# Routing two slots sooner in a hand-scheduled cross-attention and expert kernel

## The chip, the cores and the metric

The kernel runs on one core of a Trainium2 chip. The metric is the device time of one launch in microseconds (us). The core has five engines that follow instruction streams of their own and meet at semaphores: PE (TensorE, matrix products), DVE (VectorE), ACT (ScalarE), POOL (GpSimd, which here issues the indirect DMAs) and SP (SyncE, which here issues plain DMAs).

## What is computed

`x` and `ctx` have 32 batches of 512 tokens with 512 features. The first stage adds to a token a scalar of its own and one vector that its whole batch shares; the second routes each token to the best of eight experts and adds that expert's product.

```python
x = x + (layernorm(x) @ w_dec)[:, :, None] + (ctx @ w_enc)[:, None, :] + bias
z = layernorm(x)
scores = einsum('bsh,eh->bse', z, gate_w)
chosen = argmax(scores, axis=-1)
x = x + z + einsum('bsef,bse->bsf', einsum('bsh,efh->bsef', z, expert_w), one_hot(chosen))
```

## The kernel before

There are two passes that run at the same time.

**The scoring pass** takes the 16384 tokens in 16 steps (`NS`) of 1024 tokens (two batches). Transposed copies of `ctx` and `x` come in by DMA, two pieces of 1 MB of each per step, into three buffers each. PE multiplies each piece in two chunks of 128 features: `score_ctx(s, c)` (L588) and `score(s, c)` (L618), c from 0 to 3. ACT copies the finished scores out (`copy_scores`, L499), PE transposes them (`transpose_scores`, L626), DVE takes the best expert (`choose`, from L898), PE counts the tokens per expert (`rank_tokens`, L658), and DVE works out each token's place (`find_entries`, L924 to L942). POOL then writes 128 tokens' records at a time into a queue per expert in DRAM (`enqueue`, L422, eight per step).

**The tiles' pass** takes the queues in tiles of 128 tokens of one expert: 135 tiles, in groups of eight. For a group DVE picks queues (`pick_full`, `pick_experts`, `pick_entries`, `pick_done`), SP fetches the records (`fetch_meta`, L404), and POOL gathers the rows of `x` (`gather`, L432). Then, per tile: ACT squares (L506), DVE and ACT make the norm's factors (`variances`, `stds`, `x_deltas`), DVE builds a one-hot table of batches for four tiles (`onehot_batches`, L1039) that PE transposes (`transpose_onehot`, L672), PE spreads the batch's vector over the tile (`spread_enc`, L681), DVE adds it (`mix`, L1048), ACT normalises (L528), PE transposes (`transpose_ln`, L689), ACT and DVE split the result into two halves of 16 bits (`high`, L536, and `low`, L1054), PE multiplies with the expert's weights in twelve matmuls (`multiply`, L710), DVE adds up (`finish`, L1062), and POOL scatters the rows to the output (L438).

**The order is written out by hand.** Each engine walks through the same numbered slots, and `slot(u)` emits what belongs to slot u. The constants in L43 to L47 say when: a step s stands at slot 8 s plus a stage's offset (`SCORE`, `ROUTED`, `RANKED`, `ENQUEUED`, `ROWS_AT`), a tile n at slot n plus an offset (`GATHER`, `SQUARE`, `MIX`, `NORM`, `MULTIPLY`, `FINISH`, `SCATTER`). From the ninth tile on, a slot of PE is one tile's transpose, spread and multiply plus what the scoring pass has there. The first two steps are `EARLY`: they already score two chunks per slot and are routed at 8. A slot has no fixed length, it only orders work within an engine. Inside a slot DVE does `finish`, `mix`, `low` and then `small(u)`, the short operations.

**At the start** the expert weights are loaded, bounded and split too. On ACT that is `weights_sum` (L479) and `split_high` (L485), on DVE `weights_plus` (L793), `weights_scale` (L811 to L821) and `split_low` (L825), one expert per slot from slot 16 (`WEIGHTS_AT`) on. These offsets are not part of the change. `multiply(0)` waits for all eight.

Of the kernel before, what the change touches and what calls it, by code (L numbers as in the profile page):

```python
# [18 lines left out]
TS = 8  # L19
# [20 lines left out]
W_HALF = HC * H  # L40
W_BATCH_E = E // 2

SCORE, ROUTED, RANKED, ENQUEUED, ROWS_AT = 6, 10, 11, 12, 16  # L43
EARLY = {ROUTED: 8, RANKED: 8, ENQUEUED: 9}
EARLY_STEPS = 2
WEIGHTS_AT, HOLD = 16, 18
GATHER, SQUARE, MIX, NORM, MULTIPLY, FINISH, SCATTER = 25, 28, 33, 34, 36, 37, 38  # L47
STEPS = NG + 5


# [52 lines left out]
def build(nc, x, xT, ctxT, w_T, heads, w_enc, mlp_bias, const, pay, blank, cols, out):  # L103
# [4 lines left out]
    with ExitStack() as stack:  # L108
# [197 lines left out]
        def half_at(u, offset):  # L306

            k, left = divmod(u - offset, 4)
            return k if left == 0 and 0 <= k < 2 * NG else None

        def weights_at(u, offset):

            return [e for e in range(E) if WEIGHTS_AT + e + offset == u]

        def weights_batch_at(u, offset):
            return [b for b in range(2) if WEIGHTS_AT + W_BATCH_E * (b + 1) + offset == u]

        def step_at(u, offset):

            s, left = divmod(u - offset, TS)  # L320
            return s if left == 0 and 0 <= s < NS else None

        def routing_at(u, stage):

            s, early = step_at(u, stage), step_at(u, EARLY[stage])
            if early is not None and early < EARLY_STEPS:
                return early
            return s if s is not None and s >= EARLY_STEPS else None

        def scored_at(s, c):  # L330

            return s * TS + SCORE + (c // 2 if s < EARLY_STEPS else c)

        def loads_at(u, used):

# [425 lines left out]
        def _(dve):  # L761
# [27 lines left out]
            def weights_plus(e):  # L789
                dve.wait_ge(w_in[e], 16)  # L790
                for c in range(HC):
                    here = w_stage[e][:, c * (H + P):c * (H + P) + P]
                    last = tt(here, here, table("ident"), ALU.add)  # L793
                last.then_inc(w_plus, 1)
# [91 lines left out]
            def add_rows(s):  # L886
                dve.wait_ge(enc_rowed, s + 1)
                n = min(s * TS + ROWS_AT + 1 - MIX + 1, NG * TS)
                if n > 0:
                    dve.wait_ge(enc_bcast, n)  # L890
                tt(enc_tab[:, :], enc_tab[:, :], ps_enc[:, :], ALU.add).then_inc(tab_set, 1)  # L891
# [111 lines left out]
            def pick_scales(g):  # L1003
                if g == 0:
                    dve.wait_ge(w_chain, 2 * len(W_CHAIN))
                tt(scale_t[:, :, :], chosen[:, :, :], spread(w_unscale[:, :].bitcast(FP32)), ALU.mult)\
                    .then_inc(scale, 1)
                dve.wait_ge(scale, at(SCALE, g, "scale_terms"))
                reduce(pick_scale[:, g * TS:(g + 1) * TS], scale_t[:, :, :], AX.X, ALU.add).then_inc(scale, 1)
# [55 lines left out]
            def small(u):  # L1065
                s = routing_at(u, ROUTED)
                if s is not None:
                    choose(s)
                s = routing_at(u, RANKED)
                if s is not None:  # L1070
                    find_entries(s)
                for offset, work in ((4, enc_columns), (5, enc_totals), (SCORE + 1, enc_totals_down),
                                     (8, split_enc_top), (9, split_enc_rest)):
                    s = step_at(u, offset)
                    if s is not None:
                        work(s)
                s = step_at(u, ROWS_AT + 1)
                if s is not None:
                    add_rows(s)
                for g in range(max(0, u // TS - 4), min(NG, u // TS)):  # L1080
                    picks = TS + ENQUEUED + TS * g if g > 0 else TS + EARLY[ENQUEUED]
                    for k, work in enumerate((pick_full, pick_experts, pick_entries, pick_done)):
                        if u == picks + k:
                            work(g)
                    if u == TS + ENQUEUED + TS * g + (4 if g > 0 else 7):
                        pick_scales(g)
                for offset, work in ((SQUARE + 1, onehot_batches), (SQUARE + 3, variances), (SQUARE + 4, x_deltas)):
                    k = half_at(u, offset)
                    if k is not None:
                        work(k)  # L1090
                for e in weights_at(u, 0):
                    weights_plus(e)
                for b in weights_batch_at(u, 1):
                    weights_widest(b)
                for b in weights_batch_at(u, 2):
                    weights_scale(b)
                for e in weights_at(u, W_BATCH_E + 4):
                    split_low(e)
# [59 lines left out]
```

## Time and profile before

| what | value |
|---|---|
| median of 3 runs (lowest, highest) | 657.02 us (656.28, 658.21) |
| the profiled execution's own time | 660.89 us |
| its span | 659.0 us |
| PE busy | 558.9 us, 85% |
| DVE busy | 473.0 us, 72% |
| POOL busy | 421.1 us, 64% |
| ACT busy | 341.9 us, 52% |
| mean of a square (L506), of a normalisation (L528) | 713 ns, 802 ns |
| mean of one enqueue, gather, scatter on POOL | 1035, 1059, 1019 ns |

A share of busy time is a mean over stages: the first 110 us are a ramp in which PE is mostly idle, and from there to the end PE hardly stops. A row of the timeline below begins with the time in us at which the group of instructions starts and its length in us; in brackets stands how long the engine sat idle before it and what it waited for.

### The profile page before, as it was taken

Reading aid. Unit: us, or ns where it says so; the run is one execution under the profiler, and the core shown is the slowest. Engines: PE = TensorE matmul, PEld = TensorE weight load, DVE = VectorE, ACT = ScalarE, POOL = GpSimd, SP = SyncE. Lnnn points to the kernel's source line nnn. Section 1 sums busy time; section 2 is a strip of 40 time slices with the busy share of each in tenths; the row PEclk is TensorE's granted clock in tenths of the full one; section 3 lists DMA queues with packets and bytes.
Section 4 is the critical chain, followed back from the end, with each engine's and each line's share of the span. In section 5 each row is a group of like instructions: output and inputs, shape, how many; then the busy total and the mean of one; then the engine's idle time right before and its main releaser. Section 6 shows DMA issues by size and latency. Waiting matters only on the chain.

```text
span 659.0 us, 14444 instructions
## 1 busy us (share of the span) xinstructions
PE 558.9 (85%) x3809; PEld 292.2 (44%) x3870; DVE 473.0 (72%) x1438; ACT 341.9 (52%) x671; POOL 421.1 (64%) x404
## 2 busy tenths in 40 slices
PE   4421536699999999999999999999999989999994
PEld 2210212355555555554555454545454545555551
DVE  4250599578787878787878787877777968787761
ACT  1030867356464646464655555555555656666640
POOL 4431635576767676767677777776767777757421
PEclk9655656799999999999999999999999999999997
DMA  8999885669696969696969696967645455434110
GB/s 303 354 334 335 323 318 141 185 186 303 205 321 194 304 215 303 201 317 201 321 164 338 209 305 199 318 195 257 166 163 148 128 136 169 150 125 130 62 80 13
DMA packets 59114, 145.29 MB, mean 220 GB/s; under 512 B 32796, under 2 KB 33180, under 8 KB 49824
## 3 DMA queue, kind: packets, MB, share of 16 engines
q0 software_dynamic: 25776, 67.54, 32.7%
q10 hardware_dynamic: 8064, 58.72, 26.0%
q1 hardware_dynamic: 25200, 18.11, 9.5%
q8 instruction: 38, 0.62, 0.4%
q14 instruction: 36, 0.29, 0.2%
HBM read 112.42 MB, written 35.83 MB: 225 GB/s over the span
## 4 chain that ended last, share of the span: by engine, by line
PE 59%; DVE 14%; DMA 10%; issue 8%; POOL 6%; ACT 2%; SPq 1%; POOLq 0%; ACTq 0%; DVEq 0%
PE ps_mm L710 40%; PE ps_lnT L689 6%; PE ps_x L618 4%; POOL queue L422 4%; PE ps_e L588 4%; DMA c_in<-in_ctxT 3%; DMA queue<-payload,entry 3%; DVE loT L1054 2%; DVE xb L1048 2%; DMA x_in<-in_xT 2%; PE ps_bcast L681 1%; PE ps_rows L672 1%; DMA meta<-queue 1%; DMA xb<-in_x,meta 1%; DVE oh L1039 1%
## 5 line engine op out<-in xcount | busy, mean ns | idle before, releaser
L710 PE MATMUL ps_mm<-w_all,hiT 128*128 x1080 | 323.8, 382 | 1.1
L710 PE MATMUL ps_mm<-w_all,loT 128*128 x540 | 205.4, 380 | 0.0
L536 ACT ACTIVATE hiT<-ps_lnT 128x512 f16<-128x512 f32 x135 | 80.6, 597 | 222.5 <-PE ps_lnT L689 222.1
L422 POOL DMA_INDIRECT queue<-payload,entry x128 | 132.4, 1035 | 92.4 <-DVE payload L942 58.0
L432 POOL DMA_INDIRECT xb<-in_x,meta x136 | 144.0, 1059 | 72.9 <-issue 36.1
L438 POOL DMA_INDIRECT out<-res,meta x135 | 137.6, 1019 | 64.1 <-issue 34.2
L1062 DVE SCALAR_TENSOR_TENSOR res<-ps_mm,pick_scale,xb 128x512 f32<-128x512 f32 x135 | 101.2, 750 | 100.7 <-PE ps_mm L710 100.1
L710 PEld LDWEIGHTS ps_mm<-w_all,hiT 128*128 128x128 f16 x1080 | 99.9, 98 | 126.4 <-issue 25.8
L528 ACT ACTIVATE ln<-xb,ln_bias,rstd 128x512 f32<-128x512 f32 x135 | 108.3, 802 | 0.0
L1048 DVE SCALAR_TENSOR_TENSOR xb<-xb,delta,ps_bcast 128x512 f32<-128x512 f32 x136 | 100.4, 738 | 8.9 <-PE ps_bcast L681 8.6
L506 ACT ACTIVATE junk<-xb,meta 128x512 bf16<-128x512 f32 x136 | 96.9, 713 | 11.8 <-DMA xb<-in_x,meta 11.8
L1054 DVE TENSOR_TENSOR loT<-ps_lnT,hiT 128x512 f16<-128x512 f32 x135 | 92.1, 683 | 0.3 <-ACT hiT L536 0.3
L689 PE MATMUL ps_lnT<-cst,ln 128*128 128x128 f32 x540 | 81.7, 274 | 8.6 <-ACT ln L528 8.6
L689 PEld LDWEIGHTS ps_lnT<-cst,ln 128*128 128x128 f32 x540 | 67.5, 141 | 35.8 <-ACT ln L528 10.0
L710 PEld LDWEIGHTS ps_mm<-w_all,loT 128*128 128x128 f16 x540 | 53.0, 98 | 64.2 <-issue 1.1
L588 PE MATMUL ps_e<-c_in,encw 128*32 128x256 f32 x512 | 46.4, 451 | 28.6 <-DMA c_in<-in_ctxT 28.6
L618 PE MATMUL ps_x<-x_in,gates 128*32 128x256 f32 x512 | 45.2, 436 | 7.7 <-DMA x_in<-in_xT 2.3
L588 PEld LDWEIGHTS ps_e<-c_in,encw 128*32 128x32 f32 x512 | 15.1, 122 | 42.0 <-issue 23.0
L681 PE MATMUL ps_bcast<-enc_tab,ohT 128*128 128x512 bf16 x75 | 28.7, 382 | 1.5 <-DVE enc_tab L891 1.5
L506 ACT ACTIVATION_READ_ACCUMULATOR junk<-xb,meta 128x1 f32 x136 | 25.9, 191 | 0.0
L833 DVE TENSOR_SCALAR enc_now<-ps_e,bias 128x8 f32<-128x8 f32 x16 | 3.5, 217 | 30.9 <-PE ps_e L596 30.9
L492 ACT ACTIVATE se<-ps_e 128x256 f32<-128x256 f32 x16 | 6.0, 378 | 37.3 <-PE ps_e L588 37.3
(113 smaller groups left out, 443.0 us busy)
## 6 DMA issues: line engine op xcount, KB each, us to landing
c_in<-in_ctxT ACTq DMA_DIRECT2D x28, 1024.0 KB
x_in<-in_xT ACTq DMA_DIRECT2D x28, 1024.0 KB, 8.9
w_all<-in_w_T SPq DMA_DIRECT2D x8, 1024.0 KB, 18.3
c_in<-in_ctxT SPq DMA_DIRECT2D x4, 1024.0 KB
x_in<-in_xT SPq DMA_DIRECT2D x4, 1024.0 KB, 15.6
meta<-queue SPq DMA_DIRECT2D x136, 3.0 KB
xb<-in_x,meta POOLq DMA_INDIRECT x136, 8.0
out<-res,meta POOLq DMA_INDIRECT x135
```

Source lines behind the costliest of these rows:

```text
L422: pool.indirect_dma_start(queue, bass.IndirectOffsetOnAxis(ap=entry[:, j:j + 1], axis=0), payload[:, s * TS + j, :], None, bounds_check=en ...
L432: pool.indirect_dma_start(xb[:, n % X_BUFS, :], None, x_rows, bass.IndirectOffsetOnAxis(ap=meta[:, n, 0:1].bitcast(U32), axis=0), bounds_c ...
L438: pool.indirect_dma_start(out_rows, bass.IndirectOffsetOnAxis(ap=meta[:, n, 0:1].bitcast(U32), axis=0), res[:, n % RES_BUFS, :], None, bou ...
L506: nc.scalar.activation(junk[:, n % 2, :], xb[:, n % X_BUFS, :], ACT.Square, scale=-1.0, bias=meta[:, n, W_XMEAN:W_XMEAN + 1].bitcast(FP32) ...
L528: nc.scalar.activation(ln2[:, n % 2, :], xb[:, n % X_BUFS, :], ACT.Identity, bias=ln_bias[:, n:n + 1], scale=rstd[:, 1, n:n + 1])\
L536: nc.scalar.activation(hiT[:, n % 2, :], ps_lnT[:, :], ACT.Copy).then_inc(hi_set, 1)
L588: last = nc.tensor.matmul(ps_e[ROWS * j:ROWS * (j + 1), 0:BLOCK], encw[:, c, :], c_in[:, m % IN_BUFS, c % 2, BLOCK * j:BLOCK * (j + 1)], s ...
L689: last = nc.tensor.transpose(ps_lnT[:, c * P:(c + 1) * P], ln2[:, n % 2, c * P:(c + 1) * P], ident)
L710: last = nc.tensor.matmul(ps_mm[:, n % 2, :], lhs[:, n % 2, xs], w[:, bass.ds(e, 1), here].rearrange("p a h -> p (a h)"), start=(k == 0), ...
L1048: stt(x_here, x_here, delta[:, n:n + 1], ps_bcast[:, :], ALU.add, ALU.add).then_inc(x1_set, 1)
L1054: tt(loT[:, n % 2, :], ps_lnT[:, :], hiT[:, n % 2, :], ALU.subtract).then_inc(lo_set, 1)
L1062: stt(res[:, n % RES_BUFS, :], ps_mm[:, n % 2, :], pick_scale[:, n:n + 1], xb[:, n % X_BUFS, :], ALU.mult, ALU.add).then_inc(res_set, 1)
```

## The change

The third and later steps score two chunks of `x` per slot, as the first two did, so that scoring takes slots 6 and 7 of a step and not 6 to 9. Routing, ranking, enqueuing and the adding of rows stand two slots sooner in each step. All stages of the tiles' pass stand two slots sooner as well. `pick_scales` of group 0 keeps its slot (8 + 10 + 9 = 27, before 8 + 12 + 7).

```diff
-SCORE, ROUTED, RANKED, ENQUEUED, ROWS_AT = 6, 10, 11, 12, 16
+SCORE, ROUTED, RANKED, ENQUEUED, ROWS_AT = 6, 8, 9, 10, 14
...
-GATHER, SQUARE, MIX, NORM, MULTIPLY, FINISH, SCATTER = 25, 28, 33, 34, 36, 37, 38
+GATHER, SQUARE, MIX, NORM, MULTIPLY, FINISH, SCATTER = 23, 26, 31, 32, 34, 35, 36
...
-            return s * TS + SCORE + (c // 2 if s < EARLY_STEPS else c)
+            return s * TS + SCORE + c // 2
...
-                    if u == TS + ENQUEUED + TS * g + (4 if g > 0 else 7):
+                    if u == TS + ENQUEUED + TS * g + (4 if g > 0 else 9):
```

No instruction is added or taken away; the streams of POOL and SP are the same, those of PE, ACT and DVE are in another order. Three places:

ACT in slots 23 to 26, before: the copy of step 2's scores (L499) stands behind three splits and two sums of the weights. (`w_all` holds the weights, `sx` the copied scores.)

```order
L485 ACTIVATE w_all<-w_all,w_scale 128x2048
L479 ACTIVATE w_all,w_sum<-w_all 128x2048
L485 ACTIVATE w_all<-w_all,w_scale 128x2048
L479 ACTIVATE w_all,w_sum<-w_all 128x2048
L473 DMA x_in<-in_xT 128x2048
L485 ACTIVATE w_all<-w_all,w_scale 128x2048
L499 ACTIVATE sx<-ps_x,enc_col 128x256
```

The same place now:

```order
L485 ACTIVATE w_all<-w_all,w_scale 128x2048
L479 ACTIVATE w_all,w_sum<-w_all 128x2048
L473 DMA x_in<-in_xT 128x2048
L499 ACTIVATE sx<-ps_x,enc_col 128x256
L485 ACTIVATE w_all<-w_all,w_scale 128x2048
L479 ACTIVATE w_all,w_sum<-w_all 128x2048
L473 DMA x_in<-in_xT 128x2048
L485 ACTIVATE w_all<-w_all,w_scale 128x2048
```

The copy moved ahead of two splits and one sum, and a load of `x` moved ahead with it.

DVE at the same place, before: the second `split_low` (L825; the first stands a few rows ahead), then step 2's `choose` (L898 to L913), then the scaling factors of the second half of the experts.

```order
L825 SCALAR_TENSOR_TENSOR w_all<-w_all,w_scale 128x2048
L898 TENSOR_REDUCE best<-ps_x 128x8
L900 TENSOR_TENSOR is_best<-ps_x,best 128x64
L904 COPY payload<-ps_x 128x8x4
L906 TENSOR_TENSOR key<-is_best,cst 128x64
L909 TENSOR_REDUCE best_key<-key 128x8
L913 TENSOR_TENSOR onehot_pad<-key,best_key 128x64
L811 TENSOR_SCALAR w_exp<-ps_mm 128x4
```

Now:

```order
L898 TENSOR_REDUCE best<-ps_x 128x8
L900 TENSOR_TENSOR is_best<-ps_x,best 128x64
L904 COPY payload<-ps_x 128x8x4
L906 TENSOR_TENSOR key<-is_best,cst 128x64
L909 TENSOR_REDUCE best_key<-key 128x8
L913 TENSOR_TENSOR onehot_pad<-key,best_key 128x64
L871 CAST enc_lhs<-enc_now 128x2x4
L873 TENSOR_TENSOR enc_rest<-enc_now,enc_lhs 128x8
L825 SCALAR_TENSOR_TENSOR w_all<-w_all,w_scale 128x2048
L924 TENSOR_TENSOR rank<-ps_route,counts 128x64
```

`choose` stands ahead of the first `split_low` and one split stands between it and `find_entries` (L924); the scaling factors come later.

DVE in the steady part, from a tile's `low` (L1054) to the one-hot table (L1039) behind `pick_experts` (L972 to L980), before:

```order
L1054 TENSOR_TENSOR loT<-ps_lnT,hiT 128x512
L845 TENSOR_TENSOR enc_terms<-gates,enc_now 128x80
L851 TENSOR_REDUCE enc_sums<-enc_terms 128x2x10
L972 TENSOR_REDUCE prefix<-pre_t 128x8
L974 TENSOR_TENSOR passed<-prefix,cst 128x64
L976 TENSOR_TENSOR start<-full,prefix 128x8
L978 TENSOR_REDUCE expert_f<-passed 128x8
L980 SCALAR_TENSOR_TENSOR start<-start,cst 128x8
L1039 TENSOR_TENSOR oh<-batch_of_col_b,meta 128x512
```

Now:

```order
L1054 TENSOR_TENSOR loT<-ps_lnT,hiT 128x512
L972 TENSOR_REDUCE prefix<-pre_t 128x8
L974 TENSOR_TENSOR passed<-prefix,cst 128x64
L976 TENSOR_TENSOR start<-full,prefix 128x8
L978 TENSOR_REDUCE expert_f<-passed 128x8
L980 SCALAR_TENSOR_TENSOR start<-start,cst 128x8
L1039 TENSOR_TENSOR oh<-batch_of_col_b,meta 128x512
```

`enc_totals` (L845, L851) stays in slot 5 of a step while the picks and the one-hot table moved to slot 3; in the same way `enc_columns` (L833, L841) no longer shares a slot with `pick_full`.

## Rows read from the trace of the kernel before

**Rows 1.** Busy time by stretch: PE, PEld, DVE, ACT, POOL, PEclk, DMA share, GB/s

```profile
200.00:300.00 100.00, 97.02 (x693) 51.20 (x704) 78.16 (x246) 54.33 (x114) 73.47 (x73) 1.00 0.80 255
```

**Rows 2.** Waits of PE in 130 to 200, 200 to 500, 500 to 650: total, times, longest

```profile
PE ps_rows L672 <- DVE oh L1039: 1.2, 2, 0.6
...
PE ps_rows L672 <- DVE oh L1039: 5.7, 9, 0.9
...
PE ps_lnT L689 <- ACT ln L528: 3.0, 1, 3.0
```

**Rows 3.** PE's timeline in one steady step

```profile
233.76 0.60 PE L689 MATMUL ps_lnT<-cst,ln 128*128 128x128 f32 x4
...
237.68 0.60 PE L689 MATMUL ps_lnT<-cst,ln 128*128 128x128 f32 x4
...
255.17 0.60 PE L689 MATMUL ps_lnT<-cst,ln 128*128 128x128 f32 x4
...
258.63 0.60 PE L689 MATMUL ps_lnT<-cst,ln 128*128 128x128 f32 x4
...
261.87 0.60 PE L689 MATMUL ps_lnT<-cst,ln 128*128 128x128 f32 x4
...
263.29 0.40 PE L672 MATMUL ps_rows<-ident_b,oh 128*128 128x128 bf16 x4 [0.60 <-DVE oh L1039]
```

**Rows 4.** DVE's timeline in the same step

```profile
255.37 0.75 DVE L1062 SCALAR_TENSOR_TENSOR res<-ps_mm,pick_scale,xb 128x512 f32<-128x512 f32 x1 [0.97 <-PE ps_mm L710]
...
257.30 0.22 DVE L833 TENSOR_SCALAR enc_now<-ps_e,bias 128x8 f32<-128x8 f32 x1
...
257.63 0.32 DVE L958 TENSOR_TENSOR full_i<-counts,cst 128x8 int32<-128x8 f32 x1
...
259.36 0.75 DVE L1062 SCALAR_TENSOR_TENSOR res<-ps_mm,pick_scale,xb 128x512 f32<-128x512 f32 x1
```

**Rows 5.** PE's timeline in the ramp

```profile
124.16 1.11 PE L689 MATMUL ps_lnT<-cst,ln 128*128 128x128 f32 x4 [4.77 <-ACT ln L528]
```

**Rows 6.** POOL's timeline in the ramp

```profile
91.80 1.02 POOL L422 DMA_INDIRECT queue<-payload,entry  x1 [11.52 <-DVE payload L942]
93.12 1.91 POOL L422 DMA_INDIRECT queue<-payload,entry  x1 [0.31 <-issue]
...
106.22 2.67 POOL L422 DMA_INDIRECT queue<-payload,entry  x1 [0.30 <-issue]
119.19 1.05 POOL L432 DMA_INDIRECT xb<-in_x,meta  x1 [10.30 <-DMA meta<-queue]
```

**Rows 7.** ACT's timeline in the ramp

```profile
78.82 1.99 ACT L485 ACTIVATE w_all<-w_all,w_scale 128x2048 f16<-128x2048 f32 x1
...
84.50 0.45 ACT L499 ACTIVATE sx<-ps_x,enc_col 128x256 f32<-128x256 f32 x1
```

**Rows 8.** DVE's timeline in the ramp

```profile
87.25 0.16 DVE L811 TENSOR_SCALAR w_exp<-ps_mm 128x4 int32<-128x4 int32 x1
...
88.22 2.34 DVE L825 SCALAR_TENSOR_TENSOR w_all<-w_all,w_scale 128x2048 f16<-128x2048 f32 x1
...
91.82 2.34 DVE L825 SCALAR_TENSOR_TENSOR w_all<-w_all,w_scale 128x2048 f16<-128x2048 f32 x1
...
105.70 2.34 DVE L825 SCALAR_TENSOR_TENSOR w_all<-w_all,w_scale 128x2048 f16<-128x2048 f32 x1
```

**Rows 9.** POOL's timeline in the steady part

```profile
254.41 0.98 POOL L422 DMA_INDIRECT queue<-payload,entry  x1 [1.83 <-DVE payload L942]
...
267.32 1.05 POOL L432 DMA_INDIRECT xb<-in_x,meta  x1 [0.30 <-issue]
...
287.47 0.98 POOL L422 DMA_INDIRECT queue<-payload,entry  x1 [1.81 <-DVE payload L942]
```

**Rows 10.** ACT's timeline in the steady part

```profile
272.58 0.80 ACT L528 ACTIVATE ln<-xb,ln_bias,rstd 128x512 f32<-128x512 f32 x1
```

**Rows 11.** The tile `xb` in 200 to 480, its DMAs from issue to landing

```profile
DMA to landing us min/median/max: 4.4/8.5/9.9
```

## The prediction

> **What bounds the kernel now.** I read the busy shares by stretch first, then PE's waits, then the timelines of PE, DVE and POOL in one steady step and in the ramp. From about 130 us to the end PE is the bound: between 200 and 300 it is busy for 97.02 of 100 us at full clock, POOL for 73 and DVE for 78 [rows 1]. What is left of PE's waiting there has one address: the transposes of the one-hot table wait for DVE, 6.9 us in eleven steps up to 500, and after that there is one stop of 3.0 us for ACT's normalisation [rows 2]. So in the steady part only that 0.63 us per step can be had, since the change takes no work from PE. The rest of PE's idle time is the ramp. It ends in a chain that PE doesn't set: routing of step 2 on DVE, eight enqueues on POOL (91.80 to 106.22 + 2.67 = 108.89), the fetch of group 1's records, the gather of the ninth tile at 119.19 after 10.30 of waiting [rows 6]. ACT squares that tile just ahead of normalising the third, so PE, which has begun to multiply, stops again for 4.77 and goes on at 124.16 [rows 5].
>
> **The change, part by part.** *The steady part.* Slots are counted within a step of 33.06 us (254.41 to 287.47 [rows 9]). On PE a slot with nothing but a tile lasts 258.63 to 261.87 = 3.24, one with a transpose of scores 255.17 to 258.63 = 3.46, one with one chunk 233.76 to 237.68 = 3.92 [rows 3]. On DVE slot 4 lasts 255.37 to 259.36 = 3.99, of which 1.93 (to 257.30) are the three long operations of a tile, 0.33 `enc_columns`, and 1.73 (from 257.63) `pick_full` and `x_deltas` [rows 4]. Slot 5, with `enc_totals`, the picks and the one-hot table, lasts until the table is there, just before 263.29 [rows 3, 4], so some 3.9. In slots 4 and 5 PE needs 3.46 + 3.24 = 6.70 and DVE 7.9: DVE starts slot 4 only 0.20 behind PE and ends slot 5 too late, which is the 0.60 at 263.29.
>
> Now `pick_full` and `x_deltas` stand in slot 2: 1.93 + 1.73 = 3.66, against a PE slot with a chunk of `ctx`, about 3.92. The picks and the table stand in slot 3 without `enc_totals`: under 3.9, against another PE slot with a chunk. The slots 4 and 5 keep `enc_columns`, `enc_totals` and `pick_entries`, and no one-hot table ends there; the table of the other half stands in slot 7, where PE has two chunks. PE would only wait if DVE were 0.8 late (263.29 less 0.60 less 261.87, the time that the transposes take to come up in their slot [rows 3]). So the wait goes: −6.9, bounds 0 (another wait of the same size comes) and −6.9. What is late next is nothing on DVE. POOL comes nearest: it is idle for only 1.8 of a step's 33.06 [rows 9], and for 1.2 after.
>
> The two chunks side by side cost nothing: the same matmuls, and no DMA is wanted sooner than three buffers allow, since a piece's load is issued one slot after its buffer's last chunk and both moved. The loads of `x` are issued in slots 7 and 0 in place of 0 and 2, so that four loads stand farther apart than before.
>
> *The ramp.* The copy of step 2's scores waited on ACT behind weights: it ran at 84.50, and the split at 78.82 is the place where it stands now [rows 7]. That is 5.7 sooner, less some 0.3 because PE's bounds of the weights come after the first two chunks now. Behind the copy the six scaling operations leave the way to the enqueues (87.25 to 88.22 = 0.97 [rows 8]) and two operations of about 0.2 enter it; one `split_low` stands in it as before. So the first enqueue starts 5.4 + 0.6 = 6.0 sooner, at 85.8. What is queued behind on DVE pays: it waits for the scores with no `split_low` to fill the time, so that the eight splits end some 3 us later than before, and they still stand beside the enqueues.
>
> The eight enqueues take 8 × (0.97 + 0.31) = 10.2 when nothing disturbs them and took 17.1, because five began inside a `split_low` and stood until it ended. The one at 93.12 took 1.91: the split ran from 91.82 to 94.16, and 95.03 is that end plus one undisturbed 0.9 [rows 6, 8]. The one at 91.80, begun 0.02 ahead of the split, took 1.02. Laid out by hand against the new order (splits at about 86.1, 90.3, 94.5, 98.0, 101.3), the second, fourth, sixth, seventh and eighth enqueue begin inside a split, and the last ends at 104.6, 4.3 sooner. The seventh misses by 0.1: begun a moment earlier it is free and the last ends at 101, 7.9 sooner.
>
> The Trainium skill has this as a rule (SBUF — State Buffer, Who interferes with whom): DVE and GpSimd share a pair of ports as an exclusive lock, and the order of issue decides who blocks for the other's whole instruction. The trace agrees: 1.02 for the one issued first, 1.91 for the one issued second. By that rule the near miss can fall either way, which is the rival with the larger gain.
>
> Fetch and gather follow at the same distance as before. PE's own way to the first multiply gets no shorter, as the splits end later; by the same layout, an estimate, it is ready for the third tile at about 120. So the third tile is normalised 4.3 to 4.7 sooner, not two slots sooner: −4.5, bounds 0 and −7.9. The gathers of the second group stand between the enqueues of step 3 on POOL in the same order, so the shift lasts.
>
> *The end.* The stop of 3.0 [rows 2] comes from POOL's last sixteen enqueues. Two chunks of `ctx` (at most 0.68 each) fall into the stretch ahead of it, and PE comes 0.6 sooner through the lost wait. I take 0.
>
> *Sum.* The profiled execution: 660.89 − 4.5 − 6.9 = 649.5. The median of the runs lies 3.87 below the profiled time, so 657.02 − 11.4 = **645.6**.
>
> **The rivals.**
>
> *A, the table's wait is replaced.* If DVE is late in another slot by as much, only the ramp pays: 657.02 − 4.5 = 652.5. For it: DVE is busy for 78 of 100 us, and its slot 3 lies close to PE's. Against it: the 0.8 of tolerance.
>
> *B, the ramp gives nothing.* If all enqueues that can meet a split do, or the record fetch lands behind loads of `x` issued sooner: 657.02 − 6.9 = 650.1. For it: the splits end later.
>
> *C, the ramp gives more.* If the seventh enqueue slips ahead of its split, −7.9: 657.02 − 7.9 − 6.9 = 642.2. Against all of it: PE's own first tiles.
>
> *D, slower: the gather behind the enqueues lands late.* In each step the gather at 267.32 [rows 9] is the one with least room. Its tile's square stands ahead of the normalisation at 272.58, which ends at 273.38 [rows 10]; PE wants it in the slot that follows the one at 237.68 + 33.06 = 270.74, at 270.74 + 3.92 or later, so it has 1.3 to spare, and 0.7 when a step is 0.6 shorter. It lands in about 4.4, the shortest of the gathers, whose median is 8.5 [rows 11]. If loads now fall beside it and it takes 8.5, PE stops for 8.5 − 4.4 − 0.7 = 3.4 in each of eleven steps: 657.02 + 37 − 11.4 = 683. It decides from a landing of 6.1 on (4.4 + 0.7 + 11.4/11). Against it: the `ctx` load nearest to it is issued some 3 us ahead, while POOL has only enqueues beside it.
>
> The Trainium skill speaks for D (DMA: Bandwidth & Descriptors, SWDGE vs HWDGE vs iDMA): descriptors of GpSimd and of the hardware queues feed different internal queues of the same DMA engines, which take turns. By that rule a gather beside a load is slowed; no row shows this gather beside one.
>
> *E, the order doesn't matter.* If POOL sets the step, nothing is won: 657. For it: 1.8 idle of 33.06. Against it: PE has the 97%.
>
> **How the numbers follow.** Chances: forecast 0.46, A 0.10, B 0.15, C 0.15, D 0.08, E 0.06. The range from 641.0 to 652.5 covers forecast, A, B and C, 0.86, less a little for sizes that I have wrong. A measurement of this kernel can tell about 0.3% (2 us) from no change. Faster: forecast, A, B and C, 0.86. Same: E, 0.06. Slower: D, 0.08.
>
> **What would show it.** Right: no wait of L672 for L1039 in the list of PE's waits between 200 and 500; steps 32.4 apart on POOL; the copy of step 2's scores near 79, the first enqueue near 86, the gather of the ninth tile near 115, the third tile's transpose near 119.7. Wrong: squares that wait for gathers in each step (D), a new waiting line on PE (A), a gather at 119 (B) or at 112 (C), POOL without idle time (E).

## The result and the profile after

| | median of the runs | lowest to highest | ratio to the kernel before |
|---|---|---|---|
| before, same group of runs | 657.47 us | 656.28 to 658.21 | |
| after | 647.84 us | 644.41 to 648.91 | 0.9848 [0.9823, 0.9874] |
| after, measured again (last group of runs) | 644.70 us | 642.84 to 646.27 | 0.9810 [0.9786, 0.9834] |

Faster, by 9.6 us in the first comparison and by 13.1 in the second (657.83 before), 1.5 and 1.9%. The forecast was 11.4. The profiled execution of after took 647.24 with a span of 645.3; the span before was 659.0. Here and below medians are of all runs of a kernel, while the ratios leave out four runs, of three of the experiments' kernels, that lie over 1.5% above the shortest of their kernel.

PE is busy through the steady part now. The row of busy time by stretch in after, to be held against [rows 1]:

```profile
200.00:300.00 100.00, 100.00 (x724) 52.00 (x713) 80.48 (x251) 56.72 (x118) 75.43 (x75) 1.00 0.87 263
```

PE's waits in after, from 130 to 500 and from 500 to 645 (total, times, longest), against [rows 2]:

```profile
PE ps_lnT L689 <- ACT ln L528: 1.4, 3, 0.6
...
PE ps_lnT L689 <- ACT ln L528: 3.4, 1, 3.4
```

The wait of the transposes of the one-hot table is gone; a small one for the normalisation has come, and the stop ahead of the last step is still there. To see where the time went I cut the span at three places that both kernels have: the first transposes of step 2's `ctx` scores (L596), and the 5th and the 25th of the transposes of the one-hot table (L672), which move with the tiles' pass. PE's timeline of before at these places:

```profile
68.66 0.69 PE L596 MATMUL ps_e<-cst,se 128*128 128x128 f32 x2 [0.51 <-ACT se L492]
...
164.09 0.40 PE L672 MATMUL ps_rows<-ident_b,oh 128*128 128x128 bf16 x4 [0.62 <-DVE oh L1039]
...
495.05 0.40 PE L672 MATMUL ps_rows<-ident_b,oh 128*128 128x128 bf16 x4 [0.60 <-DVE oh L1039]
```

and of after, with the first multiplication and the third tile's transposes [rows 5]:

```profile
67.03 0.69 PE L596 MATMUL ps_e<-cst,se 128*128 128x128 f32 x2 [0.50 <-ACT se L492]
...
114.88 1.02 PE L710 MATMUL ps_mm<-w_all,hiT 128*128 x2
...
117.90 0.60 PE L689 MATMUL ps_lnT<-cst,ln 128*128 128x128 f32 x4
...
154.77 0.39 PE L672 MATMUL ps_rows<-ident_b,oh 128*128 128x128 bf16 x4
...
479.77 0.39 PE L672 MATMUL ps_rows<-ident_b,oh 128*128 128x128 bf16 x4
...
522.62 1.11 PE L689 MATMUL ps_lnT<-cst,ln 128*128 128x128 f32 x4 [3.40 <-ACT ln L528]
```

Cut like this, the traces of the main kernels read as follows. Each number is a difference of two such rows, or of one and the span.

| us | start, to L596 | ramp, L596 to the 5th table | ten steps, 5th to 25th | the rest |
|---|---|---|---|---|
| before | 68.66 | 95.43 | 330.96 | 163.95 |
| after | 67.03 | 87.74 | 325.00 | 165.53 |
| after, second trace | 65.50 | 87.47 | 325.39 | 163.64 |
| before, table first | 65.08 | 92.93 | 322.90 | 164.19 |
| before, loads later | 65.16 | 88.95 | 330.86 | 163.13 |
| after, gathers one slot sooner | 64.76 | 86.20 | 322.97 | 160.47 |

The start is chance: it ends when loads of `ctx` land, the three kernels from "before" in the table run the same program up to there, and they have 65.1, 65.2 and 68.66. The trace of before is the late one. So of the 13.7 us between the spans of before and after 1.63 aren't the change's, and 3.16 of the 17.0 to the second trace.

In the ramp, the copy of step 2's scores and POOL's enqueues stand much sooner. ACT, POOL and DVE in after, against [rows 6 to 8]:

```profile
77.29 0.45 ACT L499 ACTIVATE sx<-ps_x,enc_col 128x256 f32<-128x256 f32 x1
...
101.49 0.33 ACTq L473 DMA_DIRECT2D x_in<-in_xT  x1
```
```profile
83.58 1.02 POOL L422 DMA_INDIRECT queue<-payload,entry  x1 [5.57 <-DVE payload L942]
84.91 2.34 POOL L422 DMA_INDIRECT queue<-payload,entry  x1 [0.31 <-issue]
...
91.48 1.45 POOL L422 DMA_INDIRECT queue<-payload,entry  x1 [0.30 <-issue]
...
96.77 1.94 POOL L422 DMA_INDIRECT queue<-payload,entry  x1 [0.30 <-issue]
103.31 2.28 POOL L432 DMA_INDIRECT xb<-in_x,meta  x1 [4.60 <-DMA meta<-queue]
```
```profile
84.04 2.33 DVE L825 SCALAR_TENSOR_TENSOR w_all<-w_all,w_scale 128x2048 f16<-128x2048 f32 x1
...
91.39 0.69 DVE L1039 TENSOR_TENSOR oh<-batch_of_col_b,meta 128x512 bf16<-128x512 bf16 x1
...
102.32 2.34 DVE L825 SCALAR_TENSOR_TENSOR w_all<-w_all,w_scale 128x2048 f16<-128x2048 f32 x1
...
105.31 0.68 DVE L891 TENSOR_TENSOR enc_tab<-enc_tab,ps_rows 128x512 bf16<-128x512 bf16 x1
...
106.51 2.34 DVE L825 SCALAR_TENSOR_TENSOR w_all<-w_all,w_scale 128x2048 f16<-128x2048 f32 x1
```

With the 1.63 us of the start taken off, the enqueues begin 6.6 sooner, the last begins 7.8 sooner, the gather of the ninth tile comes 14.3 sooner, and the third tile is transposed 4.6 sooner, without a stop. So the gather no longer sets the ramp. What is left is PE's own way: PE waits for a table that DVE makes between the last two splits, and from there on it works almost without a stop until it multiplies, 47.85 behind L596 (before: 47.97), much of it at the lower clock. PE's row of that wait, and the busy times of 95 to 115:

```profile
106.13 0.59 PE L681 MATMUL ps_bcast<-enc_tab,ohT 128*128 128x512 bf16 x1 [3.70 <-DVE enc_tab L891]
```
```profile
95.00:115.00 20.00, 13.06 (x96) 5.93 (x97) 19.38 (x51) 14.95 (x24) 10.35 (x8) 0.59 0.64 199
```

In the steady part ACT's squares now wait for their tiles, once in most steps. One such row of after, then POOL ahead of it and at the head of two steps, against [rows 9]:

```profile
261.48 0.72 ACT L506 ACTIVATE junk<-xb,meta 128x512 bf16<-128x512 f32 x1 [1.61 <-DMA xb<-in_x,meta]
```
```profile
250.91 1.33 POOL L422 DMA_INDIRECT queue<-payload,entry  x1 [0.31 <-issue]
252.55 0.97 POOL L422 DMA_INDIRECT queue<-payload,entry  x1 [0.30 <-issue]
...
256.38 1.05 POOL L432 DMA_INDIRECT xb<-in_x,meta  x1 [0.30 <-DVE res L1062]
...
275.70 0.98 POOL L422 DMA_INDIRECT queue<-payload,entry  x1 [1.01 <-DVE payload L942]
...
307.69 0.98 POOL L422 DMA_INDIRECT queue<-payload,entry  x1 [0.71 <-DVE payload L942]
```

The enqueue at 250.91 began while DVE built a one-hot table:

```profile
250.70 0.69 DVE L1039 TENSOR_TENSOR oh<-batch_of_col_b,meta 128x512 bf16<-128x512 bf16 x1
```

It ended 0.85 us behind the table and took 0.36 more than its neighbours' 0.97. It is the first of the four enqueues ahead of the gather at 256.38, so that gather is later by as much.

### The profile page after: what moved, and what is told of

It is laid out like the page before. It is cut to its first block, busy times and chain, and to the rows that moved or that the text cites. A ratio compares the mean times of both kernels' runs of the same rounds, so it can differ in the third digit from the quotient of the medians.

```text
span 645.3 us, 14505 instructions
## 1 busy us (share of the span) xinstructions
PE 566.6 (88%) x3870; PEld 293.6 (45%) x3870; DVE 473.3 (73%) x1438; ACT 343.8 (53%) x671; POOL 423.4 (66%) x404
## 4 chain that ended last, share of the span: by engine, by line
PE 73%; DMA 9%; DVE 7%; issue 4%; POOL 3%; ACT 1%; SPq 1%; POOLq 0%; ACTq 0%; DVEq 0%
PE ps_mm L710 49%; PE ps_lnT L689 8%; PE ps_e L588 5%; PE ps_bcast L681 4%; DMA xb<-in_x,meta 4%; PE ps_x L618 4%; DMA c_in<-in_ctxT 3%; DVE w_all L825 2%; POOL queue L422 2%; DMA x_in<-in_xT 2%; DMA queue<-payload,entry 1%; PE ps_rows L672 1%; PE ps_route L658 1%; PE ps_x L626 1%; DVE res L1062 1%
## 5 line engine op out<-in xcount | busy, mean ns | idle before, releaser
L432 POOL DMA_INDIRECT xb<-in_x,meta x136 | 145.5, 1070 | 70.4 <-issue 31.9
L422 POOL DMA_INDIRECT queue<-payload,entry x128 | 134.4, 1050 | 78.9 <-DVE payload L942 44.8
L1054 DVE TENSOR_TENSOR loT<-ps_lnT,hiT 128x512 f16<-128x512 f32 x135 | 92.2, 683 | 0.3 <-ACT hiT L536 0.3
L689 PE MATMUL ps_lnT<-cst,ln 128*128 128x128 f32 x540 | 82.7, 276 | 4.8 <-ACT ln L528 4.8
L689 PEld LDWEIGHTS ps_lnT<-cst,ln 128*128 128x128 f32 x540 | 67.9, 143 | 33.2 <-ACT ln L528 7.7
L588 PE MATMUL ps_e<-c_in,encw 128*32 128x256 f32 x512 | 47.9, 463 | 25.0 <-DMA c_in<-in_ctxT 25.0
L681 PE MATMUL ps_bcast<-enc_tab,ohT 128*128 128x512 bf16 x136 | 52.7, 388 | 3.7 <-DVE enc_tab L891 3.7
L618 PE MATMUL ps_x<-x_in,gates 128*32 128x256 f32 x512 | 40.0, 437 | 4.2 <-DMA x_in<-in_xT 3.4
L588 PEld LDWEIGHTS ps_e<-c_in,encw 128*32 128x32 f32 x512 | 12.2, 121 | 41.3 <-issue 28.4
L833 DVE TENSOR_SCALAR enc_now<-ps_e,bias 128x8 f32<-128x8 f32 x16 | 3.5, 218 | 27.9 <-PE ps_e L596 27.9
```

What stands on the lines that cost most here:

```text
L422: pool.indirect_dma_start(queue, bass.IndirectOffsetOnAxis(ap=entry[:, j:j + 1], axis=0), payload[:, s * TS + j, :], None, bounds_check=en ...
L432: pool.indirect_dma_start(xb[:, n % X_BUFS, :], None, x_rows, bass.IndirectOffsetOnAxis(ap=meta[:, n, 0:1].bitcast(U32), axis=0), bounds_c ...
L588: last = nc.tensor.matmul(ps_e[ROWS * j:ROWS * (j + 1), 0:BLOCK], encw[:, c, :], c_in[:, m % IN_BUFS, c % 2, BLOCK * j:BLOCK * (j + 1)], s ...
L689: last = nc.tensor.transpose(ps_lnT[:, c * P:(c + 1) * P], ln2[:, n % 2, c * P:(c + 1) * P], ident)
L1054: tt(loT[:, n % 2, :], ps_lnT[:, :], hiT[:, n % 2, :], ALU.subtract).then_inc(lo_set, 1)
```

## Experiments

My theory: two independent gains, the table's wait in the steady part and the ramp, of which the second comes from routing ahead of the weights. The rivals: the order of scoring alone, a gain of the pass alone, and, once the trace of after was there, the question which chain sets the ramp and why the fetch of the records became so fast.

**The table first.** The kernel before, with the one-hot table as the first small work of its slot on DVE; nothing else moves.

```diff
             def small(u):
+                k = half_at(u, SQUARE + 1)
+                if k is not None:
+                    onehot_batches(k)
...
-                for offset, work in ((SQUARE + 1, onehot_batches), (SQUARE + 3, variances), ...
+                for offset, work in ((SQUARE + 3, variances), (SQUARE + 4, x_deltas)):
```

> The kernel before, with one thing moved: the one-hot table of a half group is built first among the short operations of its slot, not last, so that no other short operation stands ahead of it. Theory 1 (two separate gains: PE's wait for this table in the steady part, and the routing of step 2 that stands behind the weights in the ramp): the wait of L672 for L1039 (6.9 us up to 500) goes, steps are 32.4 long, the ramp stays as it was, about 650.5 us. Rival (the wait only moves to another line of PE, since DVE has the same work): 657 and a new waiting line of some 0.6 per step.

Measured: 650.26, ratio 0.9874 [0.9848, 0.9899], −8.0 us. PE's timeline shows tables that wait for nothing:

```profile
158.01 0.39 PE L672 MATMUL ps_rows<-ident_b,oh 128*128 128x128 bf16 x4
...
480.91 0.39 PE L672 MATMUL ps_rows<-ident_b,oh 128*128 128x128 bf16 x4
```

The ten steps fall from 330.96 to 322.90, 0.81 us a step where the listed wait was 0.63. The step is 32.29, as short as in any kernel here, POOL has 1.05 us of idle time left in it, and the stop ahead of the third tile stays (3.85). The ramp is 2.5 shorter in this trace all the same, 0.6 of it the table's wait that lies ahead of the cut. So the wait for the table was all that the steady part had to give. By the starts of the tiles' transposes (L689) the slot with the table fell from 4.95 to 4.18 and no other slot changed: the wait cost 0.77 in a usual step, more than the 0.60 listed for it, and 1.10 in one.

**Routing alone.** The changed kernel's scoring, routing and picks, with the tiles' pass in its old slots.

```diff
-SCORE, ROUTED, RANKED, ENQUEUED, ROWS_AT = 6, 10, 11, 12, 16
+SCORE, ROUTED, RANKED, ENQUEUED, ROWS_AT = 6, 8, 9, 10, 16
...
-            return s * TS + SCORE + (c // 2 if s < EARLY_STEPS else c)
+            return s * TS + SCORE + c // 2
...
-                    if u == TS + ENQUEUED + TS * g + (4 if g > 0 else 7):
+                    if u == TS + ENQUEUED + TS * g + (4 if g > 0 else 9):
```

> The changed kernel with the tiles' pass put back to its old slots (and the adding of rows with it): only scoring in pairs and routing, ranking, enqueuing and picking stand two slots sooner. Theory 1: the ramp's gain is there in full (first enqueue about 6 us sooner than before, gather of the ninth tile by about 105, no stop of PE ahead of the third tile); in the steady part the one-hot table stands in slots 1 and 5 with fewer short operations ahead of it, so that PE's wait falls from 0.6 to at most 0.2 per step: 648 to 650 us. Theory 2 (the gain is the pass itself, which starts with two slots less of scoring ahead of it): about 657.

**The pass alone.** The kernel before, with the pass in the changed kernel's slots.

```diff
-SCORE, ROUTED, RANKED, ENQUEUED, ROWS_AT = 6, 10, 11, 12, 16
+SCORE, ROUTED, RANKED, ENQUEUED, ROWS_AT = 6, 10, 11, 12, 14
-GATHER, SQUARE, MIX, NORM, MULTIPLY, FINISH, SCATTER = 25, 28, 33, 34, 36, 37, 38
+GATHER, SQUARE, MIX, NORM, MULTIPLY, FINISH, SCATTER = 23, 26, 31, 32, 34, 35, 36
```

> The kernel before with only the tiles' pass (and the adding of rows) two slots sooner; scoring, routing, ranking, enqueuing and picking stay. Theory 1: nothing in the ramp, as the routing of step 2 stays behind the weights (gather of the ninth tile near 119, the stop of PE ahead of the third tile stays or grows); the one-hot table gets away from the picks, so the steady wait goes: about 650.5 us. Theory 2: the whole gain, about 648, and a third tile sooner.

**Pairs alone.** The kernel before with two chunks of `x` per slot.

```diff
-            return s * TS + SCORE + (c // 2 if s < EARLY_STEPS else c)
+            return s * TS + SCORE + c // 2
```

> The kernel before with only the scoring of all steps in pairs (slots 6 and 7); routing and the tiles' pass stay. Theory 1: pairing alone is free, 657 within 1 us: copies and routing keep their slots, and the table stays behind the picks. Rival (pairs save or cost PE time of their own, by fewer changes between kinds of matmul or by longer slots): 2 us or more to either side, and a step that is not 33.06.

Measured, in one group of runs with the table first (before: 658.22): routing alone 651.83, ratio 0.9911 [0.9883, 0.9940]; the pass alone 651.98, 0.9910 [0.9885, 0.9934]; pairs alone 657.61, 0.9997 [0.9972, 1.0022]. Pairs cost nothing, as forecast. Routing alone takes only part of the table's wait (ten steps in 327.79, with 0.24 and 0.45 by turns left at every second table). Its ramp missed what was expected of it: the gather of the ninth tile comes at 102.36 and nothing stops the third tile any more, but the first multiplication stands 51.52 behind L596, so that the ramp still takes 92.42. So a sooner gather alone doesn't shorten PE's own way.

The pass alone has no wait for the table left from 130 to 500, and some of its steps last 32.3, but ten of them take 329.02, only 1.9 less than before: gathers wait for their records, squares for gathers, and one step lasts 36.7. From 130 to 500 and from 140 to 520:

```profile
POOL xb L432 <- DMA meta<-queue: 15.4, 7, 3.2
```
```profile
ACT junk L506 <- DMA xb<-in_x,meta: 21.9, 23, 3.6
```

So the pass needs the routing beside it to keep the steady gain. Most of what it wins alone is the ramp (88.17), though its enqueues begin where they did before (23.13 us behind L596, before 23.14). POOL in the pass alone:

```profile
101.87 2.31 POOL L422 DMA_INDIRECT queue<-payload,entry  x1 [0.30 <-issue]
112.03 1.05 POOL L432 DMA_INDIRECT xb<-in_x,meta  x1 [7.85 <-DMA meta<-queue]
```

From the start of the last enqueue to the gather are 10.16 us, and 12.97 before [rows 6]. My theory had put the ramp's gain on the routing; here it comes without. What differs is ACT: two of its loads now stand behind a square of the pass that waits for that gather. Before, they were issued at 110.36 and 110.73, into the fetch; in the pass alone they are issued after it:

```profile
115.36 0.72 ACT L506 ACTIVATE junk<-xb,meta 128x512 bf16<-128x512 f32 x1 [2.50 <-DMA xb<-in_x,meta]
115.46 0.34 ACTq L469 DMA_DIRECT2D c_in<-in_ctxT  x1
115.83 0.44 ACTq L473 DMA_DIRECT2D x_in<-in_xT  x1
```

**Loads later.** This tests that by itself: the kernel before, with three loads moved.

```diff
-                for m in loads_at(u, lambda s, h: s * TS + 2 * h + 1):
+                for m in loads_at(u, lambda s, h: s * TS + 2 * h + 1 + (3 if (s, h) == (4, 0) else 0)):
                     load_ctx(m)
-                for m in loads_at(u, lambda s, h: scored_at(s, 2 * h + 1)):
+                for m in loads_at(u, lambda s, h: scored_at(s, 2 * h + 1) + (4 - h if s == 3 else 0)):
                     load_x(m)
```

> The kernel before with three loads moved and nothing else: the two loads of x and the one of ctx that were issued at 106.07, 110.36 and 110.73, beside the last enqueue of step 2 and the fetch of group 1's records, are issued three to four slots later. Theory (the way from the last enqueue to the gather of the ninth tile, 12.97 us before and 6.54 in the changed kernel, is long only where such loads stand beside it): the gather comes about 6 us behind the last enqueue's start plus its length, the stop of 4.77 us at the third tile shrinks to under 1, and the time falls by 3 to 5 us, ratio 0.993 to 0.996. Rival (the fetch is as slow without loads, and the changed kernel's short one has another cause): the gather comes 12 to 13 us behind, the stop stays at 4 to 5 us, ratio 0.998 to 1.002.

Measured: 653.48, ratio 0.9935 [0.9912, 0.9958], as expected of the theory; the trace is of the shortest run, 650.09. POOL and ACT:

```profile
102.72 2.67 POOL L422 DMA_INDIRECT queue<-payload,entry  x1 [0.30 <-issue]
108.72 1.05 POOL L432 DMA_INDIRECT xb<-in_x,meta  x1 [3.33 <-DMA meta<-queue]
```
```profile
113.08 0.34 ACTq L469 DMA_DIRECT2D c_in<-in_ctxT  x1
113.46 0.45 ACTq L473 DMA_DIRECT2D x_in<-in_xT  x1
```

The last enqueue blocks for the same 2.67 as before, and the gather comes 6.00 us behind its start in place of 12.97. The stop at the third tile is gone and the ramp takes 88.95. The theory holds: the ramp of the kernel before was made long by three loads of 1 MB beside the landing of the enqueues and the fetch of eight records. Which of the three counts most isn't separated; in the pass alone the one issued 2.15 behind the start of the last enqueue goes with 10.16.

**Weights later, weights sooner.** Two attempts to move the splits against the routing, made ahead of the test of the loads: the first in the kernel before, the second in the changed one.

```diff
-WEIGHTS_AT, HOLD = 16, 18
+WEIGHTS_AT, HOLD = 18, 18
...
-                    if u == TS + ENQUEUED + TS * g + (4 if g > 0 else 7):
+                    if u == TS + ENQUEUED + TS * g + (4 if g > 0 else 9):
```

> The kernel before with one thing changed: the eight splits of the weights begin two slots later, so that the routing of step 2 stands ahead of them as in the changed kernel, while scoring, routing and the tiles' pass keep their slots. Theory (the ramp's gain is the order of routing and weights alone): the copy of step 2's scores comes at about 78, the first enqueue near 85, the gather of the ninth tile near 103 to 106, the third tile's transposes some 4 us sooner than before; the steady wait of the one-hot table stays at 6.9; time about 653, ratio 0.993. Rival (the gain needs the pass in sooner slots, because the splits now end later and PE's own way to the first multiply grows by as much): the gather comes sooner all the same but the third tile doesn't, ratio 0.998 to 1.003.

```diff
-WEIGHTS_AT, HOLD = 16, 18
+WEIGHTS_AT, HOLD = 15, 18
```

> The changed kernel with the weights' splits one slot sooner, one slot ahead of the routing of step 2. Theory (in the changed kernel the ramp ends in the chain of the splits, PE's own way to the first multiply, and the gather of the ninth tile has some 8 us to spare): the first multiply comes 2 to 3 us sooner than at 47.85 us behind the first transposes of the tables, the first enqueue 1 to 3 us later, and the gather of the ninth tile still stops nobody; time 645 to 646, ratio 0.981 to 0.983 against the kernel before. Rival (routing and gather still set the ramp): what the splits gain the routing loses, the third tile comes 1 to 3 us later, ratio 0.987 to 0.990.

Measured, with the kernel before at 655.11 in their group: weights later 653.86, ratio 0.9978 [0.9963, 0.9993], close to its rival's range; weights sooner 646.84, ratio 0.9877 [0.9853, 0.9901], in its rival's range. The first wasn't a clean test: with the weights' sums later on ACT the loads behind them are issued sooner, the records of the first group are then late, and POOL's enqueues stand behind gathers that wait for them:

```profile
78.26 1.45 POOL L432 DMA_INDIRECT xb<-in_x,meta  x1 [2.61 <-DMA meta<-queue]
81.72 1.64 POOL L432 DMA_INDIRECT xb<-in_x,meta  x1 [2.02 <-DMA meta<-queue]
...
89.49 2.96 POOL L422 DMA_INDIRECT queue<-payload,entry  x1 [0.30 <-issue]
```

In the second the splits do end sooner, but more enqueues meet one and the fetch meets a load (issued at 100.29):

```profile
98.02 3.08 POOL L422 DMA_INDIRECT queue<-payload,entry  x1 [0.30 <-issue]
110.22 1.05 POOL L432 DMA_INDIRECT xb<-in_x,meta  x1 [9.12 <-DMA meta<-queue]
```

The gather is back at 12.20 behind the last enqueue and the third tile waits again, for 0.29. The first multiplication, expected 2 to 3 us sooner than at 47.85 behind L596, came at 49.20. So this edit shortened neither chain, and that the splits set PE's own way to the first multiplication is argued from the order of the rows and not shown.

**Gathers sooner.** The changed kernel with each gather one slot sooner in POOL's order, the same with the splits of the last experiment, the changed kernel with two slots, and the kernel before with one slot.

```diff
-GATHER, SQUARE, MIX, NORM, MULTIPLY, FINISH, SCATTER = 23, 26, 31, 32, 34, 35, 36
+GATHER, SQUARE, MIX, NORM, MULTIPLY, FINISH, SCATTER = 22, 26, 31, 32, 34, 35, 36
```

> The changed kernel with every gather one slot sooner in the order of GpSimd, nothing else moved. Theory (what the changed kernel has left in the steady part, steps of 32.5 in place of 32.3 and squares that wait 0.5 to 2.4 us for their tile, comes from the gather behind the enqueues landing late): the squares don't wait, steps are 32.3, the stop of PE for the normalisation ahead of the last step (3.4 us) shrinks; time 644 to 646, ratio 0.980 to 0.983. Rival (GpSimd, idle for 0.7 us of a step, sets the step, or the gathers then wait for a free buffer): the squares no longer wait but the steps stay at 32.5 and the time within 1 us of the changed kernel, ratio 0.984 to 0.986.

> The changed kernel with both: the splits one slot sooner and the gathers one slot sooner. Theory (ramp bound by the splits, steady part by late gathers): the two gains add, 642 to 644, ratio 0.977 to 0.980. Rival (either of the two brings nothing): the time of the better one alone.

> The changed kernel with every gather two slots sooner. Theory (with one slot no square waits any more and PE has no stop in the steady part, so that nothing is left to win by gathers): the time of the version with one slot, ratio 0.970 to 0.974. Rival (the second slot brings the gathers ahead of more enqueues, and the fetch of records, which waits for the last enqueue, comes later): 2 to 5 us slower than that, ratio 0.975 to 0.980.

> The kernel before with every gather one slot sooner in GpSimd's order, nothing else. Theory (late gathers cost only where a gather stands behind four enqueues, and that is so in the kernel before too, under cover of the wait for the one-hot table): the steady wait of 6.9 us stays, the stop of 3.0 us for the normalisation ahead of the last step goes and up to 2 us behind it with it; time 652 to 655, ratio 0.992 to 0.996. Rival (the gain of the changed kernel with sooner gathers is of the change's own making, since the gathers were in time before): ratio 0.998 to 1.002.

| | median | ratio to before |
|---|---|---|
| changed, one slot | 636.31 | 0.9720 [0.9697, 0.9742] |
| changed, one slot, splits sooner | 641.46 | 0.9809 [0.9775, 0.9843] |
| changed, two slots | 678.57 | 1.0295 [1.0260, 1.0329] |
| before, one slot | 659.31 | 1.0005 [0.9979, 1.0032] |

The first two ratios are to 655.11, the median of before in their group, the others to 657.83.

One slot is worth far more than I expected of it: 0.9 to 1.3% over the changed kernel, by its two measurements, the largest part at the end. Each of its ten steps lasts 32.3, the ramp is 1.5 shorter, and the rest takes 160.47 in place of 165.53 (163.64 in the second trace): no stop for the normalisation is left. ACT has one wait for a gather, of 0.2 us, where the changed kernel had 18.0 in eleven from 140 to 520. The splits sooner take back more than half of it: the two edits neither add up nor give the time of the better one.

Two slots are some 38 us slower than one by the ratios, where even the rival had 2 to 5. From 130 to 500 POOL and DVE wait so:

```profile
POOL xb L432 <- DMA meta<-queue: 36.4, 9, 8.1
...
POOL xb L432 <- DVE res L1062: 15.3, 10, 6.4
```
```profile
DVE res L1062 <- DMA out<-res,meta: 58.2, 21, 7.4
```

A gather that stands at the head of POOL's queue before its record has been fetched holds up the scatters of results behind it. DVE then waits for a result buffer, 58.2 us in all, and POOL's next gather waits for DVE: a circle that closes on itself. The same begins in the kernel before with one slot, where nothing is won:

```profile
POOL xb L432 <- DMA meta<-queue: 20.4, 9, 5.9
```

The rival that the gain is of the change's making is right in its number. POOL's wait for records in the changed kernel with one slot is 5.2, and SP waits 3.0 for enqueues to land, 19.5 in the kernel before with one slot; in the ramp it was loads that made the difference, in the steady part I haven't tested it.

**The changed kernel again**, without an edit, beside the last of these.

> The changed kernel once more, beside the others of this group. Either theory: ratio 0.982 to 0.987, PE with no wait for the one-hot table, some steps of 33.0 among those of 32.3, and a stop of 2 to 4 us for the normalisation ahead of the last step. If the gather of the ninth tile comes more than 9 us behind the last enqueue's start this time, the short way of the first profile was chance and not the order of loads.

Measured: 644.70, ratio 0.9810, a little below the expected 0.982 to 0.987. The gather of the ninth tile came at 105.00, 9.71 behind the last enqueue, with the loads issued as far from it as in the first trace (4.7 and 8.9 us behind). By the mark set in the expectation, the shortness of the first trace's way (6.54) was chance, about 3 us of it: the changed kernel with gathers one and two slots sooner has its loads as far away and 9.92 and 9.96. What the order of loads gives is therefore the step from 11.9 to 13.0, in the four traces that have a load 0.15 ahead of the last enqueue and another 4.1 behind, to 9.7 to 10.0. The third tile still has no stop, and the ramp is as short (87.47), which fits a ramp that the gather doesn't set.

## Why the forecast came out, and which steps did not

*The steady term* (−6.9). The place was right: the wait of L672 is gone, pairs cost nothing, and no other DVE wait came. The size was near for a mixed reason. Ten steps lost 5.96 (5.57 in the second trace). The table's wait alone is worth 8.06 in them, as the kernel with the table first shows, more than the list of waits had said; and 2.1 (2.5) were given back, since single steps last 32.6 to 33.1 where the others last 32.3 (both traces of after). POOL's idle time at the head of a step of 32.3 came to 0.7 in place of my 1.2; with the table first it is 1.05, and the enqueue that a one-hot table holds up takes the other 0.36.

*What gave it back* is a weak form of rival D: gathers that stand behind enqueues land late, and squares wait 0.5 to 2.6 us for them. With every gather one slot sooner these waits go and all ten steps last 32.3, which shows the cause. I had asked whether one gather has 0.7 us to spare and priced the case in which it stops PE by 3.4 in every step. PE's stops were 1.4 us in all. Whether such a gather is issued too late or slowed on its way isn't separated. The Trainium skill (DMA: Bandwidth & Descriptors, SWDGE vs HWDGE vs iDMA) speaks of queues of both kinds taking turns in the same DMA engines. The gather at 256.38, with a load of `ctx` issued 3.84 us ahead of it, has its square 5.10 behind it (261.48), where the shortest landing before was 4.4 [rows 11]; that agrees in kind, but no run here prices one gather beside one load by itself.

*The ramp term* (−4.5). The first steps hit: copy 77.29 (forecast 79; with the 1.63 of the start, 78.9), first enqueue 6.6 sooner (forecast 6.0). The near miss fell to the free side: four enqueues were blocked by splits, not five, a fifth (91.48) was held for 0.48 by the one-hot table that DVE had begun at 91.39, and the last ended at 98.71, 8.6 sooner behind L596 (forecast 4.3, with 7.9 as rival C's case). The enqueue issued just ahead of a split took 1.02 again, the next one 2.34. By the rule of the lock (the Trainium skill, SBUF — State Buffer, Who interferes with whom) the near miss could fall either way. The trace agrees: the seventh enqueue was issued 0.03 ahead of its split (95.50 and 95.53) and took 0.97. The step that failed is "fetch and gather follow at the same distance as before": the distance was 6.54 and 9.71 in place of 12.97, since it depends on loads that the change moves and varies by about 3 between two traces of the same kernel. So the gather came at 103.31 (105.00 in the second trace) and not near 115, and the bound of the ramp passed to PE's own way to the first multiplication, which I had rightly put at "no shorter". That is why the third tile comes just 4.6 sooner (forecast 4.3 to 4.7) while the gather comes 14.3 sooner: the size came out by luck, by another chain than the one I took it from. Rival C, whose condition was met, did not get its −7.9 there.

But the ramp as a whole gave 7.7, not 4.6, and that I had not priced. The stop of 4.77 [rows 5] cost the kernel before its clock as well. The stretch just behind the third tile's transposes, in before and in after (PE, PEld, DVE, ACT, POOL, PEclk, DMA share, GB/s):

```profile
124.00:131.00 7.00, 6.84 (x22) 3.33 (x23) 3.58 (x11) 2.10 (x5) 5.47 (x6) 0.56 0.61 191
```
```profile
118.00:122.00 4.00, 4.00 (x28) 1.89 (x27) 3.37 (x9) 2.27 (x5) 3.09 (x4) 1.00 0.36 71
```

After the pause PE worked near the lower of its two levels, 1.2 GHz, and from the third tile's transposes to the fourth's it took 6.21 us. The same matmuls took 3.24 in the kernel with the loads later (115.72 to 118.96, full clock, no pause), so the clock cost 3.0. In after, without the pause, they took 3.92 at full clock (2.4 GHz), with a chunk of `ctx` among them, which leaves 2.3 of the ramp's gain. The remaining 0.8 is the size of one wait for the table, and one stands there: the row at 164.09, whose 0.62 lie ahead of the cut.

*The end* (0). It came to +1.6 in the first trace and −0.3 in the second. The stop of 3.0 is still there with 3.4 and 2.7. I had named its cause as POOL's last enqueues and left it at that; that the same enqueues keep the gather behind them, and that one slot takes away 5.1 us here (3.2 against the second trace), I did not see.

*The rivals.* A, B and E are out: no other wait took the table's place, the ramp gave something, POOL is not the bound. D in full, slower through late tiles, did come, in the kernel with gathers two slots sooner, but through records and not through loads beside a gather.

*The sum.* Ramp, steady part and rest give −12.1 in the first trace and −13.8 in the second, against a forecast of −11.4 and medians of −9.6 and −13.1. That the sum lies so near is in part luck, errors that cancel: the clock (−2.3, not counted) and the table (8.8 with the wait ahead of the cut, counted as 6.9) on one side, the late gathers (+2.1, not counted) and in the first trace the end (+1.6) on the other.

## What to carry to other kernels

When two chains end at nearly the same place, moving one shows the other: price the shift by the earliest of the others, and ask of each load that the move re-times whose small fetch it lands beside. Ask too what clock PE has behind a stop: here the one that went gave back 2.3 us beyond its own length. After moving a whole pipeline by equal amounts, try the distance between its stages again: here one slot on the gathers was worth some 1% on top, and the second one cost some 6%.

## What the runs showed that I had not expected

- The same path, from the start of the last enqueue to the gather that needs its records, took 6.00 and 6.65 us where no load was issued in it (loads later, weights later), 5.0 to 10.0 where the first load was issued 3.0 to 4.7 us into it, and 10.2 to 13.0 where one was issued in its first 2.3 us or 0.15 ahead of it.
- An enqueue issued inside a split ended 0.88 us behind the split's end (84.91 + 2.34 = 87.25, split to 86.37), much as before (95.03 and 94.16, 0.87): nearly the whole of the enqueue's own 0.97 comes after the split.
- The one-hot table, only 0.69 us long, holds up an enqueue in the same way: the one at 91.48 ended at 92.93, 0.85 behind the table's end at 92.08, and the one at 250.91 at 252.24, 0.85 behind 251.39.
- Gathers one more slot early in POOL's queue turned a gain of 2.8% into a loss of 3.0%, with PE's order unchanged.
